# First keys by halves, and the cross bias of layer 0 in one product per bank, in a four-layer decoder stack

### Which function is being tuned?

```python
# layer 0
h = layernorm(x); q, k, v = split(h @ qkv_w + qkv_b)             # 16 heads of 8
attn = where(causal | tgt_mask, -inf, q @ k.T * 8 ** -0.5)
x = x + softmax(attn) @ v @ proj_w + proj_b
h = layernorm(x)
q = h @ q_w + q_b;  k = enc @ k_w + k_b;  v = enc @ v_w + v_b    # cross attention, 32 keys
attn = where(enc_mask, -inf, q @ k.T * 8 ** -0.5)
x = x + softmax(attn) @ v @ out_w + out_b
x = x + gelu(layernorm(x) @ mlp1_w + mlp1_b) @ mlp2_w + mlp2_b
# layers 1 to 3
x = x + self_attention(ln1(x)) @ Wo1 + bo1
x = x + cross_attention(ln2(x), context) @ Wo2 + bo2
a, gate = split(ln3(x) @ Wp + bp)
x = x + (a * gelu(gate)) @ W2 + b2
```

### Which lines change?

The bias parts of `tail(0)` move to rows 0 and 32 of one 33-row tile that GpSimd clears, so that one product per bank brings in both; the idle products between them go from eight to three. The second turn of the tail's cross norm stands behind the first score tile; idle products are added at two places of `tail(0)`. In every `tail(n)` the second turn of the last norm stands before `values(0, 1)`. At the start the two halves of x are loaded from two queues, ahead of the constants; the first keys are projected, copied out and cut half by half, with the queries before the last heads' keys; group 1's keys are projected ahead of the maxima; some small work of GpSimd, VectorE and ScalarE changes place.

```diff
-        bias_hi, bias_lo = QX0s[0:1, 0, :], QX0s[0:1, 1, :]
+        bias_parts = QX0s[0:33, 0, :]
+        bias_hi, bias_lo = bias_parts[0:1, :], bias_parts[32:33, :]
...
         @block.sync
         def _(sp):
+            sp.dma_start(x[:, half_rows(1), :], x_dram[:, half_rows(1), :]).then_inc(x_loaded[1], 16)
             sp.dma_start(cst[:, :], consts).then_inc(consts_loaded, 16)
...
             shifts(0)
-            pool.wait_ge(keep_done, 1)
-            pool.memset(KZ[:, 2, :, :].bitcast(f32), 0.0).then_inc(zeroed_kz[2], 1)
...
+                    if (u, k) == (0, 3):
+                        bias_of(ln_nth(-1, ATTN, 1), r0[:, 1, :])
+                    if (u, k) == (2, 3):
+                        pool.wait_ge(m0_done, 3)
+                        pool.memset(bias_parts.bitcast(f32), 0.0).then_inc(bias_cleared, 1)
...
+            def first_keys_out(half):
+                src, cols = ps[:, (X_BANK, F0)[half], half_cols(half)], half_cols(half)
+                act.wait_ge((first_half_ready, k0_ready)[half], 1)
+                act.activation(XH[:, cols], src, ACT.Identity, bias=wqk[:, 0, 257:258])
+                act.wait_ge(shift_done, 1)
+                act.activation(Xt[:, cols], src, ACT.Identity, bias=qk_shift[:, 0, 1:2], scale=tK)\
+                   .then_inc((first_half_hi, k0_hi)[half], 1)
...
-            k_high0(0)
-            k_turned0(0)
+            for half in range(2):
+                first_keys_out(half)
             q_high0(0)
             q_turned0(0)
+            act.activation(KZ[:, 2, :, :].rearrange("p j k -> p (j k)"), pool_pad[:, 0:1].to_broadcast([128, G0 * T]),
+                           ACT.Copy).then_inc(zeroed_kz[2], 1)
...
-            dve.wait_ge(consts_loaded, 32)
             for k in range(2):
                 stats_of(half_rows(k), x, x_loaded[k], 16)
             for k in range(2):
                 normalise(ln_nth(-1, ATTN, k), half_rows(k))
+            dve.wait_ge(consts_loaded, 32)
...
-            first_keys(0)
+            first_keys(0, ALL)
+            first_keys(1, LOWER)
             first_queries()
-            first_keys(1)
+            first_keys(1, UPPER)
...
+            def first_k_proj():
+                pe.wait_ge(wqk_loaded[0], 16)
+                for half in range(2):
+                    dst = ps[:, (X_BANK, F0)[half], half_cols(half)]
+                    pe.wait_ge(ln_hT, half + 1)
+                    pe.matmul(dst, wqk[:, 0, 128:256], hT[:, half_cols(half)], start=True, stop=False)
+                    if half == 0:
+                        pe.wait_ge(masks_done, 1)
+                        pe.wait_ge(setup_done, 1)
+                    pe.matmul(dst, onehot[:, :], tmr[:, half_cols(half)], start=False, stop=True)\
+                      .then_inc((first_half_ready, k0_ready)[half], 1)
...
                     for t in range(TB):
-                        pe.matmul(ps[:, S0 + t, :], ones_r[0:1, :], bias_hi, start=True, stop=False)
-                        pe.matmul(ps[:, S0 + t, :], ones_r[0:1, :], bias_lo, start=False, stop=False)
-                        idle_ones(X_BANK, 2)
+                        pe.matmul(ps[:, S0 + t, :], ones_r[0:33, :], bias_parts, start=True, stop=False)
+                        if t >= 1:
+                            idle_ones(X_BANK, 1)
...
                 if n == 0:
                     turn_half(ln_nth(n, CROSS, 0), CROSS, 0)
                     pe.wait_ge(o_done, half_nth(n, 0))
-                    fold_keys_values(n, 0, range(0, 3))
+                    fold_keys_values(n, 0, range(0, 4))
+                    pe.wait_ge(o_done, half_nth(n, 1))
+                    idle_ones(F1, 2)
+                    cross_scores(0, (0,))
                     turn_half(ln_nth(n, CROSS, 1), CROSS, 1)
-                    for k in range(2):
-                        cross_scores(k)
-                    fold_keys_values(n, 0, range(3, PAIRS))
-                    idle_ones(F1, 2)
+                    cross_scores(0, (1,))
+                    cross_scores(1)
+                    fold_keys_values(n, 0, range(4, PAIRS))
+                    idle_ones(F1, 4)
...
                 turn(0)
                 turn(1)
+                if n == 0:
+                    idle_ones(S0, 2)
...
                 values(0, 0)
-                values(0, 1)
                 if n == 0:
                     idle_ones(F0, 4)
                 turn_half(ln_nth(n, FF, 1), FF, 1)
+                values(0, 1)
...
-            idle_ones(M0 + 1, 17)
+            idle_ones(M0 + 1, 13)
             pe.wait_ge(consts_loaded, 32)
-            for k in range(2):
-                turn_half(ln_nth(-1, ATTN, k), ATTN, k)
-            idle_ones(M0 + 1, 6)
-            pe.wait_ge(masks_done, 1)
-            pe.wait_ge(setup_done, 1)
-            pe.wait_ge(ln_hT, 2)
-            k_proj0(0)
+            turn_half(ln_nth(-1, ATTN, 0), ATTN, 0)
+            idle_ones(M0 + 1, 1)
+            turn_half(ln_nth(-1, ATTN, 1), ATTN, 1)
+            first_k_proj()
             q_proj0(0)
-            idle_ones(M0 + 1, 12)
+            k_proj0(1)
+            idle_ones(M0 + 1, 7)
             pe.wait_ge(bf_done, 2)
-            for m in range(0, 2):
-                row_max0(m)
-            k_proj0(1)
-            for m in range(2, 4):
+            for m in range(0, 4):
                 row_max0(m)
             values0()
-            row_max0(4)
+            for m in range(4, ROUNDS0 - 1):
+                row_max0(m)
             q_proj0(1)
-            for m in range(5, ROUNDS0):
-                row_max0(m)
+            row_max0(ROUNDS0 - 1)
```

More of the change, by code:

```diff
@@ L197, in decoder_stack_kernel @@
         cross_bias = room[0:1, 12800:13312]
-        bias_hi, bias_lo = QX0s[0:1, 0, :], QX0s[0:1, 1, :]
-        bias_cut = sem("bias_cut")
+        bias_parts = QX0s[0:33, 0, :]
+        bias_hi, bias_lo = bias_parts[0:1, :], bias_parts[32:33, :]
+        bias_cleared, bias_cut = sem("bias_cleared"), sem("bias_cut")
         OT0 = room[:, 13312:13824]
@@ L233, in decoder_stack_kernel @@
         consts_loaded, masks_loaded, w0_loaded = sem("consts_loaded"), sem("masks_loaded"), sem("w0_loaded")
-        keep_loaded = sem("keep_loaded")
+        keep_loaded, ctx_mask_loaded = sem("keep_loaded"), sem("ctx_mask_loaded")
         x_loaded = [sem("x0_loaded"), sem("x1_loaded")]
@@ L240, in decoder_stack_kernel @@
         zeroed_kz = [sem(f"zeroed_kz{u}") for u in range(RING)]
-        first_half_keys = sem("first_half_keys")
+        first_half_keys, first_half_ready, first_half_hi = (sem(name) for name in (
+            "first_half_keys", "first_half_ready", "first_half_hi"))
         setup_done, ones_written = sem("setup_done"), sem("ones_written")
@@ L504, in _ @@
             pool.memset(sel[:, :], 0.0).then_inc(zeroed, 1)
-            with nc.allow_non_contiguous_dma(reason="a mask of one byte per token, tokens onto partitions"):
-                pool.dma_start(km8[:, :], tgt_mask.rearrange("a (t p) -> p (a t)", p=128)).then_inc(keep_loaded, 16)
             for part in mcol0:
@@ L649, in _ @@
             shifts(0)
-            pool.wait_ge(keep_done, 1)
-            pool.memset(KZ[:, 2, :, :].bitcast(f32), 0.0).then_inc(zeroed_kz[2], 1)
+            with nc.allow_non_contiguous_dma(reason="a mask of one byte per token, tokens onto partitions"):
+                pool.dma_start(km8[:, :], tgt_mask.rearrange("a (t p) -> p (a t)", p=128)).then_inc(keep_loaded, 16)
             shifts(1)
@@ L657, in _ @@
             pool.memset(V2b[:, :, :], 0.0).then_inc(setup_done, 1)
-            bias_of(ln_nth(-1, ATTN, 1), r0[:, 1, :])
             for u in range(2, NG):
@@ L678, in _ @@
         def _(act):
-            for k in range(2):
-                act.dma_start(x[:, half_rows(k), :], x_dram[:, half_rows(k), :]).then_inc(x_loaded[k], 16)
+            act.dma_start(x[:, half_rows(0), :], x_dram[:, half_rows(0), :]).then_inc(x_loaded[0], 16)
             act.dma_start(tm8, tgt_mask).then_inc(masks_loaded, 16)
-            act.dma_start(em8[:, :], enc_mask).then_inc(masks_loaded, 16)
+            act.dma_start(em8[:, :], enc_mask).then_inc(ctx_mask_loaded, 16)
             act.wait_ge(zeroed, 1)
@@ L1065, in k_part, with first_keys @@
                                          op0=ALU.mult, op1=ALU.add).then_inc(k0_done, 1)
-            def first_keys(half):
-                dve.wait_ge(k0_hi, 1)
+            def first_keys(half, heads):
+                dve.wait_ge((first_half_hi, k0_hi)[half], 1)
                 dve.wait_ge(zeroed_kz[0], 1)
                 cols = half_cols(half)
-                for j in range(G0):
+                for j in heads:
                     own = slice(32 * j, 32 * j + 32)
@@ L1075, in first_keys @@
                                                    scalar=sK[own, :], in1=Xt[own, cols], op0=ALU.mult, op1=ALU.add)
-                ins.then_inc(k0_done if half == 1 else first_half_keys, 1)
+                if heads[-1] == G0 - 1:
```

(28 more changed lines are left out.)

### Where does the old version spend its time?

The page is one execution under the profiler, slowest core; times in us unless marked ns, Lnnn a source line. Parts: engine busy times, 40 slices in busy tenths (PEclk is TensorE's granted clock), DMA queues, the critical chain, the costliest instruction groups (busy, mean ns, idle before and its releaser), DMA issues.

```text
span 467.4 us, 7572 instructions; the slowest of 8 cores (463.2 to 467.4 us)
## 1 busy us (share of the span) xinstructions
PE 439.7 (94%) x2854; PEld 284.3 (61%) x2854; DVE 305.9 (65%) x682; ACT 241.9 (52%) x406; POOL 223.8 (48%) x214
## 2 busy tenths in 40 slices
PE   9889999989899999999889899999999989999986
PEld 6555645578555555553678655555553668977764
DVE  4888734464967777653776877777651684787843
ACT  4456663264565566553163566666554065357723
POOL 6344255243066778886242255778889151200000
PEclk9999999799999999999999999999999999999999
DMA  4258602101720000003300340000000000200000
GB/s 107 76 127 139 174 1 52 39 0 28 203 87 1 0 1 1 1 2 88 72 22 2 91 152 0 1 1 1 1 1 0 2 0 1 68 1 2 1 1 6
DMA packets 11015, 18.20 MB, mean 39 GB/s; under 512 B 1379, under 2 KB 9284, under 8 KB 10308
## 3 DMA queue, kind: packets, MB, share of 16 engines
q1 hardware_dynamic: 10400, 17.46, 14.8%
q10 hardware_dynamic: 548, 0.26, 0.2%
q0 software_dynamic: 32, 0.00, 0.0%
HBM read 16.87 MB, written 0.07 MB: 36 GB/s over the span
## 4 chain that ended last, share of the span: by engine, by line
PE 75%; DVE 10%; ACT 7%; POOL 3%; issue 3%; DVEq 0%; POOLq 0%; ACTq 0%
PE ps L1770 11%; PE ps L1751 10%; PE ps L1533 4%; PE ps L1728 3%; PE ps L1655 3%; PE ps L1710 3%; PE ps L1605 3%; PE ps L1973 3%; PE ps L1790 2%; PE ps L2015 2%; PE ps L1991 2%; POOL Psum L618 2%; PE ps L1573 2%; PE ps L2129 2%; PE ps L1659 2%
## 5 line engine op out<-in xcount | busy, mean ns | idle before, releaser
L862 ACT ACTIVATE room<-ps 128x1024 f32<-128x1024 f32 x64 | 65.6, 1024 | 59.8 <-PE ps L1751 31.7
L1277 DVE TENSOR_REDUCE mcol<-ps 128x2 f32<-128x1024 f32 x64 | 77.5, 1220 | 23.9 <-PE ps L1728 23.7
L517 POOL TENSOR_TENSOR rstd<-veps,mhalf 128x2 f32<-128x2 f32 (+1 forms) x22 | 15.1, 689 | 115.0 <-DVE veps L1048 114.9
L618 POOL TENSOR_TENSOR Psum<-Psum,room 128x1024 f32<-128x1024 f32 x28 | 66.8, 2386 | 2.0
L1770 PE MATMUL ps<-room,V 128*64 128x512 f32 x256 | 62.4, 606 | 0.0
L614 POOL TENSOR_TENSOR Psum<-room 128x1024 f32<-128x1024 f32 x16 | 38.1, 2384 | 33.8 <-ACT room L862 19.2
L1533 PE MATMUL ps<-ones_r 128*128 128x512 f32 x112 | 36.9, 457 | 1.1 <-POOL ones_r L500 1.1
L1751 PE MATMUL ps<-QK,KD 64*128 64x512 f32 x192 | 34.0, 431 | 1.6 <-ACT room L862 1.3
L1751 PE MATMUL ps<-QK 64*128 64x512 f32 x192 | 34.4, 408 | 0.9 <-ACT Um L775 0.9
L1770 PEld LDWEIGHTS ps<-room,V 128*64 128x64 f32 x256 | 15.3, 136 | 29.7 <-issue 28.9
L729 ACT ACTIVATE room<-ps 128x1024 f32<-128x1024 f32 (+2 forms) x24 | 21.0, 880 | 15.9 <-PE ps L1605 15.9
(11 more groups left out here) (277 smaller groups left out, 1002.2 us busy)
## 6 DMA issues: line engine op xcount, KB each, us to landing
wraw<-in_w_attn SPq DMA_DIRECT2D x3, 1024.0 KB, 7.8
wx<-in_w_cross SPq DMA_DIRECT2D x3, 1024.0 KB, 9.7
wc<-in_w_ctx SPq DMA_DIRECT2D x3, 768.0 KB, 6.3
wf<-in_w_ff SPq DMA_DIRECT2D x3, 768.0 KB, 8.1
wvo_even<-in_w_attn SPq DMA_DIRECT2D x2, 1024.0 KB, 9.7
room<-in_w_attn SPq DMA_DIRECT2D x1, 1024.0 KB, 9.4
wf<-in_w SPq DMA_DIRECT2D x1, 768.0 KB, 6.4
QK<-hTl SPq DMA_DIRECT2D x12, 64.0 KB, 2.2
```

The costliest lines, as they stand in the source:

```text
L618: pool.tensor_tensor(Psum[:, :, :], Psum[:, :, :], Pt[:, c % 2, s, :, :], ALU.add)\
L862: act.activation(Pt[:, c % 2, s, :, :], ps[:, S0:S0 + 2, :], ACT.Exp, scale=SCALE).then_inc(s_exp, 1)
L1277: dve.tensor_reduce(mcol[:, :, t], ps[:, bank:bank + 2, :], X, ALU.max, negate=True).then_inc(d_max, 1)
```

### How fast was the old version?

| | us |
|---|---|
| median of 3 runs | 468.6 |
| lowest, highest | 468.04, 468.69 |
| the profiled execution, its own time | 469.09 |
| its span on the slowest core (core 2) | 467.4 |
| spans of cores 0, 4 and 6, mean granted clock 1.000 | 463.2, 464.4, 463.5 |
| spans of cores 1, 2, 3, 5 and 7, clock 0.993 to 0.996 | 466.6, 467.4, 466.9, 467.0, 465.7 |
| PE's wait ahead of the second half's gates, layer 1, core 2 | 0.65 |

### What was predicted before the run?

The prediction took chains, not throughput, to bound the kernel where the change acts. On the slowest core 4.1 + 3.0 + 0.8 = 7.9 us, less about 0.6, gave 7.3 gained: 461.3 us, range 459.0 to 466.0.

### Did it help?

New time over old: 0.9891, so faster.

The changed kernel takes 463.39 us (12 executions, 461.13 to 466.18), the kernel before 468.64 us beside it (12 executions). The ratio is 0.9891, with a 95% interval of 0.9866 to 0.9916: 5.2 us faster, about 1.1%. The forecast was 461.3 us, in a range of 459.0 to 466.0. Some executions of the experiments ran with cores of one die at a lower granted clock through a long stretch and took 480 us or more; the times leave them out, and where the profile is such an execution, for the start alone, only cores 4 to 7 are read.

A forecast was written before the change was run, and what follows sets the result against it.

The forecast's parts named there:

- The tail: Layer 0's tail: first cross score near 84.8, about 4 us earlier than on core 2; 4.1 us in the sum.
- fewer one-row products run in a row: Layer 0's tail: the reason given for expecting the granted clock's fall, which costs 2.9 us, to go.
- The stretch of bias and idle products: Layer 0's tail: one 33-row product per bank and three idle products take some 3.0 us from 78.7; turn at about 81.7.
- The fall: Layer 0's tail: the granted clock's fall from 1.00 to 0.50 on core 2, costing 2.9 us, was expected to go.
- The start: Kernel start: keys by halves, first keys near 9.7, first maximum near 14.8; some 3 us should reach the end.
- The swap of the last value products: Two tails: second turn ahead of the last value products partly closes the 0.65 us gap before the gates; 0.4 us each.
- the deduction: Slowest core's sum: about 0.6 us taken off 7.9 for waits that open behind, leaving 7.3.
- the strongest way to slower: Start or later tail: clock falls in new places, 3 us at each of two, plus delayed loads: 470 us; slower 0.07.

### Why was the prediction right, and where its sum was off?

The kernel went from 468.64 to 463.39 us mainly because the cross bias of layer 0's tail comes in by one product of 33 rows per bank, where it came in by two products of one row. With only the one-row products put back into the changed kernel it took 468.0 us (ratio 0.9963 against 0.9891 for the whole change), so 3.4 of the 5.2 us hang on this. Part of it is a shorter stretch: four products fewer, 2.75 us and not 3.6 from the first bias product to the first turn. The larger part is TensorE's clock: from the output projection to the first maximum of the cross scores the one-row products took 8.4 to 10.5 us, where the changed kernel takes 6.46. With the one-row products the granted clock fell from full (2.4 GHz) to half (1.2 GHz) while they ran or within about 2 us behind them, although TensorE had no gap. Counted over all profiled cores, 16 of 20 fell there with one-row products (5 of 8 in the kernel before, 3 of the 4 that can be read with the start alone changed, 8 of 8 with one row and fewer idle products), and 6 of 40 with products of 33 rows.

The clock is not the whole of it. The cores that kept their clock throughout ended at 463.2 to 464.4 us before and at 457.6 to 458.9 after: this gain of about 5.5 us is the shorter tail, the earlier start and the swap of the last value products. On top of it the slowest core before paid 2.9 us for its fall in the tail, and the slowest core after paid for two falls in its profiled execution. The forecast took the fall away and put no new one in its sum.

Point by point:

- **The tail was forecast at 4.1 us on a core that had lost its clock.** Right in mechanism; measured 4.9 on core 2: from the start of the output projection to the first maximum of the cross scores it took 11.34 us before and 6.46 after. Of this, 2.9 us are the clock (11.34 against 8.40 on a clean core before), the rest is the shorter stretch and the order. Its reason for the clock was "fewer one-row products run in a row". The runs bear this out as far as they go: with 33 rows and eight idle products no core fell, with one row and three idle products all did, so the shorter stretch does not hold the clock. Whether it is the larger number of rows or the smaller number of short-row products (four and not eight) was not tried. The idle products may help: with one row 8 of 12 cores fell beside eight of them and 8 of 8 beside three, with 33 rows none of 8 and 6 of 32, which is too few cores to tell.
- **The stretch of bias and idle products was forecast at 3.0 us.** It took 2.75. A single product is no cheaper for having few rows: with one row, with 33 and with 128 it took 0.49 to 0.50 us behind a product of another kind and about 0.39 behind one of its own. What was saved is their number, 16 before and seven after. The Trainium skill's "TensorE: Matmul & The Clock Gate", in "Why this matters for your kernels", says that a single product over 32 rows lasts as long as one over 128; the trace agrees, with 0.49 us for both 33 and 128 rows.
- **The fall was forecast to go.** It went on most cores, not on all: in the profiled execution core 7 still fell in the tail, at a cost of 1.6 us (8.10 and not 6.46 from projection to first maximum). With the slowest of eight cores as the metric, 6 falls in 40 are felt.
- **The start was forecast at 3.0 us.** First keys at 9.7 and first maximum at 14.8 were expected; they came at 10.02 and 14.85 on core 2, and 2.6 us reached the tail. But with the start changed alone the kernel took 468.53 us (ratio 0.9997): none of it was left on the slowest core. The new tail alone gives 3.0 us (ratio 0.9937) of the 5.2; the 2.2 us more that the whole change gives come from the start and the swap together, and the intervals of the two ratios overlap.
- **The swap of the last value products (behind the second turn of the last norm, and no longer ahead of it) was forecast at 0.8 us.** Right in mechanism and size: from the first half's gates to the second's 0.34 us was gained in each of two tails. The gap ahead of the second half's gates, 0.65 us before, closed, and one of 0.25 opened ahead of the turn. Behind the first cross maximum 1.0 us was gained in all on core 2 (378.4 to 377.4), and where only the start or only layer 0's tail was changed, without the swap, nothing was (378.2 to 378.4 on the cores read); 0.3 us of it is not assigned.
- **The step that failed is the deduction, 0.6 us "for waits that open behind".** The terms came to 8.5 us on core 2, above the 7.9 forecast, and only 5.2 us arrived, so the deduction was 3.3 us. The new terms that it should have held are falls of the clock and a wait for a load. TensorE now is ready for layer 0's value weights at 16.3 to 17.0 us, where the value products began at 18.8 to 20.0 before; the load did not move with it and comes as late as 18.3. On core 7 the wait was 1.97 us, the clock fell behind it, and the turn of the maxima (the transposition of the maxima that ends the first group's rounds) came 3.2 to 3.6 us later than on the two other cores with a late load. This was in the forecast only as the strongest way to slower: a fall in a new place at the start, and delayed loads.
- **Which cores fall at the start can be read from their wait.** Over the profiled cores with the changed start and nothing to cover the load, five of 28 fell between 15 and 25 us: they had waited 1.97, 1.92, 1.86, 1.74 and 1.73 us. None of the others had waited more than 1.34. With one more round of maxima, or with five idle products, ahead of the load's first use, no core of 16 fell, though only three of the 16 had a load so late that they would have waited 1.7 to 2.0 us, an estimate from when TensorE would have been ready. The forecast's reason for a fall at the start, fewer idle products around the projections, is not borne out: these 16 cores had no more of them there. The page "TensorE: Matmul & The Clock Gate" of the Trainium skill, in the same section "Why this matters for your kernels", advises against idle gaps between bursts of products; the falls behind these waits agree in kind, but at most 1.97 us of wait was enough here, less than the gap that the page names, and the measurement decides.
- **What all this costs the metric shows in the executions.** In all 12 of the changed kernel at least two cores lost clock somewhere, and the slowest core was always one of them: its mean clock was 0.989 in the four slowest executions (465.87 to 466.18 us) and 0.996 in the two fastest (461.13 and 461.17). The forecast of 461.3 us fits an execution with only small falls. That the measured time lies within the range is in part luck: the terms came out larger than forecast, and falls that the sum left out took the surplus away and more.

Open: covering the load gave 463.11 and 462.8 us, not clear of the 463.39 of the change, so the fall at the start accounts for core 7 in the profiled execution, and is not shown to be the whole of the 2.1 us between the forecast and the measured time. A third fall, between 35 and 45 us, costs 1.6 us (53.2 us from the turn of the maxima to the projection and not 51.6). It appeared on 10 of 44 profiled cores with the changed start and on none of 16 without it; TensorE's waits around it are alike on cores that fall and cores that don't, and its cause was not tried.

### What carries over to other kernels?

Products with one row can cost more than their own time: where several stand in a chain, look at the granted clock of the stretch on every core, and stack the parts into one product with more rows. When a chain is moved forward, list the loads that it consumes and move them, or put other work ahead of their first use, since a wait that is harmless in itself can be followed by a clock fall that costs more than the wait. With the slowest of eight cores as the metric, price a rare event by the chance that any core has it, not by its mean.

### What was not expected of the hardware?

- TensorE's clock fell while it was busy without a gap. In the kernel with one-row products and three idle ones, seven of eight cores showed a granted clock of 0.50 to 0.61 between 80 and 84 us, with PE busy 4.00 of 4.00 us.
- The same loads land at very different times: the four loads of layer 0's other weights, issued at about the same time (the last at 8.1 to 8.2 us on core 2), released their waiter at 14.6 us on core 2 before and at 17.9 after. In the second case the DMA share of this core was 0.00 to 0.11 between 12 and 14 us with the load still open; why was not tried.
